# A bias added by TensorE in the bank, and the two parts of r taken straight from the bank

## The edit

b1 becomes a float16 pair in two rows of a small tile (b1rows: the even rows the high part, the odd ones the low part, made once from b1, the scale s1 and two columns of signs). Each spectrum bank begins with a matmul of a tile of ones (two rows of 32 are one) with b1rows, and the transform along the height accumulates onto it; the four banks of a half use four row tiles of 32. The tables of the height transform are scaled by 8 instead of 32, so that relu of the bank is r without a further factor. rsum, its semaphore and two of the three b1 loads are gone; ScalarE and VectorE read the bank. The order of both engines' programs changes, also in the first image. Waits of TensorE on spec_sum become waits on rl_ready with the same counts.

```diff
-Z_EVAC = 2.0 ** -7
+P_SCALE = 8.0
+Z_EVAC = 2.0 ** -7 / P_SCALE
...
-    put("height", H_SCALE * hgt.transpose(1, 0, 2))
-    put("xf", H_SCALE * xf)
+    put("height", P_SCALE * hgt.transpose(1, 0, 2))
+    put("xf", P_SCALE * xf)
...
+    odd = np.arange(128)[:, None] % 2
+    put("coef", np.concatenate([np.broadcast_to([1, 2.0 ** -8, 1, 2.0 ** -7], (128, 4)), 1 - 2 * odd, odd], axis=1))
...
-        rsum = sb("rsum", [128, 9, CH])
...
-        b1s = sb("b1s", [128, 3, CH])
+        b1raw = sb("b1raw", [128, 2, CH])
+        b1signed = sb("b1signed", [128, 2, CH], f16)
+        b1rows = sb("b1rows", [128, 2, CH], f16)
+        b1ones = sb("b1ones", [128, 128], f16)
+        s1odd = sb("s1odd", [128, 1])
...
         def b1_loads():
-            yield b1s[:, 0:2, :], b1h.rearrange("(o h) n -> o h n", o=1).to_broadcast([128, 2, CH])
-            for ri in range(2):
-                yield b1s[64 * ri:64 * ri + 64, 2, :], b1[ri].rearrange("(o b) n -> o (b n)", o=1).to_broadcast([64, CH])
...
+                        pe.wait_ge(b1_ready, 6)
...
-                    pe.wait_ge(spec_sum, 9 * b + 2)
+                    pe.wait_ge(rl_ready, 9 * b + 2)
                     pe.wait_ge(zh_ready, 9 * b + 8)
                     pe.wait_ge(zl_ready, 9 * b + 8)
+                for slot in range(4):
+                    rows = slice(32 * slot, 32 * slot + 32)
+                    mm(spec_bank(4 * half + slot)[:, 0:CH], b1ones[rows, :], b1rows[rows, half, :], True, False, skip_group_check=True)
                 for of, w in ((0, 0), (0, 1), (1, 0)):
                     for t in (3, 0, 1, 2):
                         for slot in range(3 if t == 3 else 4):
                             rows = slice(32 * slot, 32 * slot + 32)
                             last = mm(spec_bank(4 * half + slot)[32 * t:32 * t + 32, 0:CH], height[rows, w, 0, rows],
-                                      z[rows, of, 4 * half + t, :], of == 0 and w == 0, of == 1, skip_group_check=True)
+                                      z[rows, of, 4 * half + t, :], False, of == 1, skip_group_check=True)
...
             def p3_last(b):
 
-                pe.wait_ge(spec_sum, 9 * b + 3)
+                pe.wait_ge(rl_ready, 9 * b + 3)
                 pe.wait_ge(zh_ready, 9 * b + 9)
                 pe.wait_ge(zl_ready, 9 * b + 9)
-                mm3(spec_bank(8)[:, 0:CH], [xf[:, s, :] for s in range(2)], [z[:, s, 8, :] for s in range(2)], True, True).then_inc(spec_prod, 1)
+                both = b1rows[0:32, :, :].rearrange("k h (b a n) -> k (h b) a n", b=2, a=2)
+                for ri in range(2):
+                    mm(spec_bank(8)[64 * ri:64 * ri + 64, 0:CH], b1ones[0:32, 0:64], both[:, :, ri, :], True, False, skip_group_check=True)
+                mm3(spec_bank(8)[:, 0:CH], [xf[:, s, :] for s in range(2)], [z[:, s, 8, :] for s in range(2)], False, True, skip_group_check=True).then_inc(spec_prod, 1)
...
             def r_high(b, u):
                 rows = BC if u in SHORT_UNITS else 128
-                act.wait_ge(spec_sum, 9 * b + u + 1)
-                nc.scalar.activation(r[0:rows, 0, u, :], rsum[0:rows, u, :], ACT.Relu).then_inc(rh_ready, 1)
+                act.wait_ge(spec_prod, 9 * b + u + 1)
+                nc.scalar.activation(r[0:rows, 0, u, :], spec_bank(u)[0:rows, 0:CH], ACT.Relu).then_inc(rh_ready, 1)
 
             def weight_high(dst, src, scale, ready):
...
-                    if u >= 6:
-                        r_high(b, u - 6)
+                    for v in {5: (0, 1), 6: (2,), 7: (3,)}.get(u, ()):
+                        r_high(b, v)
 
                 for m in range(Y_ITEMS):
                     if more:
                         y_copy(b + 1, m)
-                    r_high(b, m + 3)
+                    for u in {0: (4,), 1: (5, 6), 2: (7,), 3: (8,)}.get(m, ()):
+                        r_high(b, u)
                     if first and m == 2:
...
-            def spectrum_sum(b, u):
+            def r_low(b, u):
                 rows = BC if u in SHORT_UNITS else 128
                 dve.wait_ge(spec_prod, 9 * b + u + 1)
-                nc.vector.scalar_tensor_tensor(out=rsum[0:rows, u, :], in0=spec_bank(u)[0:rows, 0:CH], scalar=H_EVAC,
-                                               in1=b1s[0:rows, u // 4, :], op0=ALU.mult, op1=ALU.add).then_inc(spec_sum, 1)
-
-            def r_low(b, u):
-                rows = BC if u in SHORT_UNITS else 128
-                dve.wait_ge(spec_sum, 9 * b + u + 1)
                 dve.wait_ge(rh_ready, 9 * b + u + 1)
-                nc.vector.scalar_tensor_tensor(out=r[0:rows, 1, u, :], in0=rsum[0:rows, u, :], scalar=0.0, in1=r[0:rows, 0, u, :],
+                nc.vector.scalar_tensor_tensor(out=r[0:rows, 1, u, :], in0=spec_bank(u)[0:rows, 0:CH], scalar=0.0, in1=r[0:rows, 0, u, :],
                                                op0=ALU.max, op1=ALU.subtract).then_inc(rl_ready, 1)
...
                     low(z[:, 1, u, :], b_bank[u % 3][:, 0:CH], Z_EVAC, z[:, 0, u, :]).then_inc(zl_ready, 1)
                     if first and u == 1:
+                        split_b1()
+                    if first and u == 3:
                         largest_weight()
-                    if first and u == 3:
+                    if first and u == 4:
                         largest_bias()
-                    if first and u == 4:
-                        scale_b1()
-                    if u >= 5:
-                        spectrum_sum(b, u - 5)
-
-                for u in range(4):
+                    for v in {5: (0, 1), 6: (2,), 7: (3,)}.get(u, ()):
+                        r_low(b, v)
+
+                for u in range(4, 9):
                     r_low(b, u)
-                spectrum_sum(b, 4)
-                spectrum_sum(b, 5)
-                if first:
-                    second_scales()
-                for u in range(6, 9):
-                    spectrum_sum(b, u)
-                    r_low(b, u - 2)
+                    if first and u == 5:
+                        second_scales()
                     if first and u == 7:
                         bias_low(*bias_parts, bias_ready)
-                r_low(b, 7)
-                r_low(b, 8)
                 if first:
                     weight_low(*w2_parts, w2_ready)
...
+            nc.vector.memset(b1ones[:, :], 0.0).then_inc(b1_ready, 1)
+            dve.wait_ge(b1_ready, 1)
+            for slot in range(4):
+                nc.vector.memset(b1ones[32 * slot:32 * slot + 2, :], 1.0).then_inc(b1_ready, 1)
...
-            def scale_b1():
+            def split_b1():
 
                 dve.wait_ge(b1_in, 16 * N_B1)
-                do(nc.vector.tensor_scalar(b1s[:, :, :], b1s[:, :, :], s1[:, :], 0.5, ALU.mult, ALU.mult))
+                do(nc.vector.tensor_scalar(b1signed[:, :, :], b1raw[:, :, :], s1[:, :], 0.5, ALU.mult, ALU.mult))
+                do(nc.vector.scalar_tensor_tensor(out=s1odd[:, :], in0=s1[:, :], scalar=0.5, in1=coef[:, 5:6], op0=ALU.mult, op1=ALU.mult))
+                do(nc.vector.tensor_scalar(b1signed[:, :, :], b1signed[:, :, :], coef[:, 4:5], None, ALU.mult))
+                nc.vector.scalar_tensor_tensor(out=b1rows[:, :, :].rearrange("k a n -> k (a n)"), in0=b1raw[:, :, :].rearrange("k a n -> k (a n)"),
+                                               scalar=s1odd[:, :], in1=b1signed[:, :, :].rearrange("k a n -> k (a n)"), op0=ALU.mult, op1=ALU.add).then_inc(b1_ready, 1)
```

More of the change, by code:

```diff
@@ L165 @@
 TABW = TAB16W = 0
-for _name, _wide in (("width", 256), ("own", 128), ("block3", 128), ("const", 64), ("sign", 3), ("coef", 4), ("impulse", 128), ("row0", 128)):
+for _name, _wide in (("width", 256), ("own", 128), ("block3", 128), ("const", 64), ("sign", 3), ("coef", 6), ("impulse", 128), ("row0", 128)):
     TAB[_name] = (TABW, TABW + _wide)
@@ L199, in constants @@
     put("sign", sign)
-    put("coef", np.broadcast_to([1, 2.0 ** -8, 1, 2.0 ** -7], (128, 4)))
+    odd = np.arange(128)[:, None] % 2
+    put("coef", np.concatenate([np.broadcast_to([1, 2.0 ** -8, 1, 2.0 ** -7], (128, 4)), 1 - 2 * odd, odd], axis=1))
     whole = np.ones((SIDE, SIDE // 2 + 1))
@@ L370, in spectral_block_kernel @@
         spec_prod = sem("spec_prod")
-        spec_sum = sem("spec_sum")
+        b1_ready = sem("b1_ready")
         rh_ready, rl_ready = sem("rh_ready"), sem("rl_ready")
@@ L408, in b1_loads @@
         def b1_loads():
-            yield b1s[:, 0:2, :], b1h.rearrange("(o h) n -> o h n", o=1).to_broadcast([128, 2, CH])
-            for ri in range(2):
-                yield b1s[64 * ri:64 * ri + 64, 2, :], b1[ri].rearrange("(o b) n -> o (b n)", o=1).to_broadcast([64, CH])
+            yield b1raw[:, :, :], b1h.rearrange("(o h) n -> o h n", o=1).to_broadcast([128, 2, CH])
         def w2_loads():
@@ L677, in p4 @@
                     if j == 0:
-                        pe.wait_ge(spec_sum, 9 * b + 6)
+                        pe.wait_ge(rl_ready, 9 * b + 6)
                     elif j == 1 and more:
@@ L683, in p4 @@
                         pe.wait_ge(zl_ready, 9 * b + 9)
```

(8 more changed lines are left out.)

## The computation

```python
xf = jnp.fft.rfftn(xb, axes=(1, 2), norm='ortho')        # xb: group norm of x, 4 blocks of 96
r1 = relu(_block_mul(xr, w1[0]) - _block_mul(xi, w1[1]) + b1[0])
i1 = relu(_block_mul(xr, w1[1]) + _block_mul(xi, w1[0]) + b1[1])
r2 = _block_mul(r1, w2[0]) - _block_mul(i1, w2[1]) + b2[0]
i2 = _block_mul(r2, w2[1]) + _block_mul(i1, w2[0]) + b2[1]
out = jnp.fft.irfftn(lax.complex(r2, i2), s=(H, W), axes=(1, 2), norm='ortho')
x = x + out + (xb @ bias_w.T + bias_b)
```

## Baseline

| | before |
|---|---|
| median of three runs | 442.46 us |
| the profiled execution, its own time / its span | 442.63 us / 440.8 us |
| TensorE busy | 401.7 us (91%), 8530 matmuls |
| VectorE busy | 315.6 us (72%) |
| ScalarE busy | 225.6 us (51%) |
| rsum (line 1059, VectorE), 128 x 384 | 546 ns each, 72 in all, 38.1 us |
| r, low part (line 1066, VectorE) | 548 ns each, 72 in all, 37.3 us |
| r, high part (line 897, ScalarE) | 519 ns each, 72 in all, 37.2 us |
| chain that ended last | PE 82%, DVE 9%, ACT 4%, issue 4%, DMA 1% |
| mean granted TensorE clock | 0.965 |
| loads in the first 33 us | 205 to 233 GB/s |

### One profiled run, no edit

One profiled execution on the slowest core, in us unless ns is written; L12 is line 12 of the kernel. 1 busy time (PEld: TensorE's weight loads), 2 busy tenths in 40 slices (PEclk: granted clock), 3 DMA queues, 4 the chain that ended last, 5 costly groups with the idle time before them and its releaser, 6 DMA issues.

```text
span 440.8 us, 19270 instructions
## 1 busy us (share of the span) xinstructions
PE 401.7 (91%) x8530; PEld 356.2 (81%) x8530; DVE 315.6 (72%) x768; ACT 225.6 (51%) x504; POOL 84.4 (19%) x72
## 2 busy tenths in 40 slices
PE   4429969998999999999999999999999899995996
PEld 4427859987898989988898989888898789883894
DVE  3684986777668686768668686868767676869424
ACT  2542577426653476426662566438652576436320
POOL 0000100630009000630027000710036000880000
PEclk9857969999999999999999999999999999999899
DMA  7770000053001700053001700161003500130004
GB/s 218 205 233 1 4 1 3 27 177 126 3 5 37 288 2 5 27 181 121 3 5 71 256 3 4 39 232 58 5 3 128 198 3 4 39 146 1 4 4 144
DMA packets 12567, 33.24 MB, mean 75 GB/s; under 512 B 4994, under 2 KB 6692, under 8 KB 12484
## 3 DMA queue, kind: packets, MB, share of 16 engines
q1 hardware_dynamic: 12484, 32.00, 20.8%
HBM read 16.26 MB, written 12.58 MB: 65 GB/s over the span
## 4 chain that ended last, share of the span: by engine, by line
PE 82%; DVE 9%; ACT 4%; issue 4%; DMA 1%; DVEq 0%; SPq 0%; ACTq 0%
PE bank L552 82%; DVE r L1066 2%; DVE rsum L1059 2%; DVE z L991 1%; DMA x_sb<-in_x 1%; DVE y L991 1%; ACT yraw L867 1%; ACT r L897 1%; ACT junk L875 1%; ACT z L907 1%; ACT biasw L901 1%; DVE g L1218 0%; DVE o_sb L1082 0%; ACT w2s L901 0%; ACT junk L878 0%
## 5 line engine op out<-in xcount | busy, mean ns | idle before, releaser
L552 PE MATMUL bank<-biasw,y 128*64 128x384 f16 x1152 | 112.8, 341 | 0.0
L552 PEld LDWEIGHTS bank<-biasw,y 128*64 128x64 f16 x1152 | 94.2, 196 | 3.1 <-DVE rsum L1059 0.3
L552 PE MATMUL bank<-w2s,rho 128*64 128x96 f16 x3072 | 85.0, 207 | 0.2 <-issue 0.2
L552 PEld LDWEIGHTS bank<-w2s,rho 128*64 128x64 f16 x3072 | 80.1, 109 | 4.4 <-issue 2.9
L853 POOL TENSOR_TENSOR x_sb<-x_sb,added 128x384 f32<-128x384 f32 x56 | 74.6, 1368 | 0.0
L907 ACT ACTIVATE z<-bank 128x384 f16<-128x384 f32 x72 | 35.2, 489 | 67.1 <-PE bank L552 66.5
L552 PE MATMUL bank<-tab,x_sb 128*128 128x128 f32 x384 | 53.5, 295 | 10.0 <-DMA x_sb<-in_x 6.2
L552 PE MATMUL bank<-w1R,y 128*128 128x192 f16 (+3 forms) x768 | 59.8, 228 | 3.1 <-issue 2.6
L552 PEld LDWEIGHTS bank<-tab,x_sb 128*128 128x128 f32 x384 | 49.2, 204 | 13.5 <-issue 7.0
L991 DVE SCALAR_TENSOR_TENSOR z<-bank,z 128x384 f16<-128x384 f32 x72 | 40.0, 557 | 28.1 <-ACT z L907 27.8
L851 POOL TENSOR_TENSOR x_sb<-x_sb,added 128x384 f32<-128x384 f32 x8 | 8.1, 1006 | 259.7 <-DVE yraw L1047 231.1
(11 more groups left out here) (104 smaller groups left out, 433.0 us busy)
## 6 DMA issues: line engine op xcount, KB each, us to landing
x_sb<-in_x SPq DMA_DIRECT2D x16, 768.0 KB, 7.1
out<-o_sb SPq DMA_DIRECT2D x14, 768.0 KB, 3.8
y<-y SPq DMA_DIRECT2D x24, 128.0 KB, 2.7
out<-o_sb SPq DMA_DIRECT2D x8, 192.0 KB, 2.1
tab<-in_tab SPq DMA_DIRECT2D x1, 672.0 KB, 6.1
o_sb<-in_bias_wt SPq DMA_DIRECT2D x4, 144.0 KB, 2.9
b1s<-in_b1h SPq DMA_DIRECT2D x1, 384.0 KB, 5.2
tab<-in_tab SPq DMA_DIRECT2D x1, 291.5 KB, 3.0
```

The lines of the kernel that those rows point to most:

```text
L552: return nc.tensor.matmul(o, lhsT, rhs, start=start, stop=stop, **kw)
```

## Forecast, written ahead of the run

The prediction took TensorE as the bound from the second image on (busy 91% of the span); its terms summed as 442.5 + 4.0 - 4.0 + 2.5 - 0.9 - 0.4 to 443.7 us, range 439.5 to 448.

## Measured

Change in run time: -0.44%.

The changed kernel takes 440.32 us (median of 20 runs, 439.26 to 442.14) beside 442.31 us for the kernel before (20 runs); the ratio is 0.9956 with a 95% interval of 0.9941 to 0.9972. It is faster, by about 2 us.

The account below looks back on a forecast made before the run.

Parts of the forecast that it names:

- First image: First image: b1's split ahead of the searches starts GpSimd 2 to 3 us later, delaying ScalarE, then TensorE: plus 2.5 us.
- the adds: TensorE, every image: ten added matmuls of 384 columns cost an estimated 0.5 us per image, 4 us for eight.
- Last image: Last image: TensorE waits 0.85 us for rsum, 3.37 us for rho; removing five VectorE operations gives back about 4 us.
- Five operations gone: Last image, VectorE: five operations of 0.55 us fewer give back about 4 us.
- Steady images: Steady images: added matmuls cost 0.5 us per image; freed VectorE time buys no more than about 0.1 us per image.
- Start: Start: TensorE waits 8.4 us for b2row behind the loads; two replicated 96 KB loads fewer give about 0.9 us.
- The strongest way to the faster side: Whole kernel: added tiles hide (1 us in all), an existing wait absorbs GpSimd's delay: 439.0 us; over 0.5% faster: 0.22.
- The slow way: Added matmuls: four row tiles run one after another at 0.16 us each: 450 us; chance of over 0.5% slower: 0.35.

## Review

### Why the prediction of 443.7 us missed the direction

The measured 440.32 us lies inside the range of 439.5 to 448 us, but the kernel became about 2 us faster where a rise of 1.2 us was forecast. The main cause of the measured outcome is VectorE's queue in the last image, where no work of a next image fills TensorE: with five rsum operations gone and four low parts of r taken earlier, VectorE reaches rho 9.29 us instead of 12.05 us after the first height matmul, and that image takes 42.49 instead of 45.94 us (-3.45 us; in it are 18 matmuls that took 2.90 us at a lower granted clock and now take 1.74). Nine idle VectorE operations (of the size of rsum, their result read by nobody) put into the last image alone, with every other part of the change kept, brought it to 46.62 us and the kernel from 440.32 to 443.87 us. That ScalarE had to wait for the sums was no measurable part of it: five idle operations gave 441.54 us, and 441.52 us when ScalarE had to wait for them.

This gain was forecast. The step that failed is the first image: the forecast added 2.5 us for GpSimd's later start and nothing for what the shorter VectorE queue gives back in that image. By stages, as forecast and as the two profiled executions show them (their spans differ by 3.0 us, the medians by 2.0):

- First image, forecast at +2.5 us and +0.5 us for the adds, measured -0.62 us. The forecast said that GpSimd, and behind it ScalarE and TensorE, would come later, and that was so, at half the size: GpSimd started at 47.67 instead of 45.45 us, ScalarE had the scale at 56.19 instead of 54.96, and TensorE went on from its wait for ScalarE's copy at 59.05 instead of 57.83 us, 1.22 us later. With the old order put back and b1 split in an idle stretch of VectorE the kernel took 437.92 us, 2.4 us less by the medians and 1.26 us less up to the second image by the traces. What was left out is what the same stage gets back. VectorE, without sums, came to rho at 63.20 instead of 63.75 us, and TensorE began the second batch of rho matmuls at 64.09 instead of 64.62 us: a loss of 1.22 us had become a lead of 0.53. The clock is not the reason. In the run with idle operations in the second to the seventh image, whose first image is that of the changed kernel, no matmul was slow here, and the second batch still began 5.03 us after TensorE had gone on (5.04 in the changed kernel, 6.79 before), after a wait of 1.17 us for rho. Five profiled executions with the changed first image took 54.30 to 54.58 us in it, against 54.92 in the one of the kernel before. No run put the sums back into the first image, so this part is read from the traces and not shown by an experiment.
- Last image, forecast at -4 us and +0.5 us for the adds, measured -3.45 us: the size is right, and VectorE's queue was the right place, but only part of it is the five sums. Five idle operations brought back 0.95 us of the 2.76 us by which rho came earlier and 1.2 us of time (441.54 us); nine brought back 2.44 us and 3.55 us of time. "Five operations gone" missed that the low parts of units 0 to 3 had moved out of the way too, so the agreement to 0.05 us is partly luck.
- Steady images, forecast at +2.6 us for six, measured +1.0 us. The two traces differ here in gaps of TensorE's stream too (3.3 us before, 1.3 after), and images without a gap take 0.3 to 0.4 us more each, 1.7 to 2.5 us for six. The sign is right, and both terms behind it were too small. The three groups of adds hold TensorE for 0.27, 0.27 and 0.28 us, 0.82 us per image instead of 0.5; with them taken out the kernel took 433.87 us. Against that, an image without adds takes 0.3 to 0.64 us less than before, where 0.1 us was forecast. In the image looked at, 0.54 us of it lies between the last height matmuls and the first rho matmuls (2.84 instead of 3.38 us), 0.33 of it one wait for ScalarE's copy of the width transform that is gone. VectorE's freed time itself is worth nothing there: thirty idle operations of 0.55 us in six images left the time at 439.82 us. Whether it is that ScalarE no longer waits for the sums was not tried in these images.
- Start, forecast at -0.9 us for two loads fewer, measured +0.10 us to the first height matmul: nothing was gained in this pair. TensorE's wait for the second layer's bias rows stayed 8.4 us. VectorE began to build the added map 0.48 us earlier (36.51 instead of 36.99 us), and by the first height matmul, behind the split of b1, that was gone. The start differs by up to 1.4 us between profiled executions with the same code (43.48 to 44.90 us), so a single pair can't size this term.

The strongest way to the faster side that was named had two halves, adds that cost 1 us in all and a delay absorbed in the first image. The first did not happen. The second came true only in its result: the delay did reach TensorE and was paid back later in the same image. Its time was also added up wrongly: 442.5 + 1.0 - 4.0 + 0 - 0.9 - 0.4 is 438.2 us, not 439.0, and both lie below the stated range. The slow way, four row tiles one after another at 0.16 us each, adds 0.44 us per half and comes to 450.7 us, above the range.

The Trainium skill, TensorEngine Tiling (Array Packing), section Tiling Modes, states that a change of tiling mode drains the engine. The traces are in line with that: 18 matmuls of 384 columns in two column halves take 1.74 us, 0.19 us a pair, but a pair of them that changes the shape before and after it, as the add of the last unit does, holds the stream for 0.28 us. No run here separates the drain itself.

### What to carry to other kernels

Price the work taken off an engine by stage: in a pipelined loop whose filler covers it, 0.55 us operations were free, and in the last turn without filler their queue set the time. When an edit delays one chain in a stage, follow the stage to its end, to the next wait, before adding the delay to the sum. Work that is inserted ahead of a chain that crosses engines belongs in an idle stretch: moving the split of b1, with the searches for the largest weight and bias back in their old places, gave as much again as the whole change (437.92 us after 440.32, from 442.31).

### What the runs showed that was not expected

TensorE's stream has gaps that no semaphore explains. The largest are all in the same part of an image (the small tiles of the first layer or of the height transform) and, in all eight profiled executions, in the second and the fourth image; what differs from one execution to the next is their length, 0.34 to 1.78 us. Two executions have one more: the kernel before 1.42 us in the seventh image, the run with the split of b1 moved 0.81 us in the sixth. The longest was followed by slow matmuls. This is the timeline of the run with five idle VectorE operations in each of the second to the seventh image:

```profile
202.97 0.45 PE L556 MATMUL bank<-w1R,y 128*32 128x96 f16 x20 [1.78 <-issue]
...
205.19 1.18 PE L556 MATMUL bank<-z,tab 32*32 32x384 f16 x45
```

The 45 tiles took 1.18 instead of 0.79 us. The table of stretches has the granted clock in its fourth column (after us, busy time and count), then the share of time in which the DMA engines were busy, and GB/s; it stands for the same run:

```profile
190.00:200.00 10.00, 10.00 (x150) 1.00 0.82 294
200.00:210.00 10.00, 8.22 (x139) 0.83 0.06 24
210.00:220.00 10.00, 9.90 (x236) 1.00 0.01 3
```

TensorE had been busy throughout the first stretch, at 2.4 GHz; after the gap the mean of the second is 0.83, so part of it ran at 1.2 GHz. That image took 52.48 instead of 48.99 us: the gap of 1.78 us and as much again. Two runs with the same VectorE queue in the last image (five idle operations, with and without ScalarE waiting for them) show it as well: three waits of TensorE of 0.42, 0.50 and 1.03 us each time, and the 18 matmuls after them took 3.16 us in one and 1.74 us in the other.

The DMA packets of the traces say what the gaps have in common. The page of the changed kernel lists, beside the kernel's own transfers, a queue of instructions (packets, MB, share of the DMA engines):

```profile
q8 instruction: 68, 1.11, 1.1%
```

Each of the 22 waits that the eight traces put down to no semaphore ends 1.2 to 1.6 us after a packet of 16 KB on this queue has landed; in the run above it landed at 201.53 us, and TensorE went on at 202.97. Before each wait over 0.3 us this queue had landed nothing for 12.6 to 14.9 us, and transfers of x and of the result were under way when the packet started (DMA engines 82% busy in the 10 us before 200 us). So TensorE most likely stood still for its own instructions. No run moved these transfers, so that is a reading of the traces and not shown. The gaps and short waits of this kind make single executions differ (3.3 us of them before, 1.5 us after), which is why the verdict rests on the medians.
